# Loop registers set without a load, small matrices made by ScalarE, and the coupling matrix requested after the second gather has landed

## The diff under test

- Every loop register is set to 1 by an instruction of its own engine before the loop and is loaded from `again` at the end of the loop's body. The wait for `consts_set` moves to the two places that use those constants, late in the sweep.
- SyncE asks for the coupling when the second gather has landed (`gathered[1]`), where it went by an increment that GpSimd issues behind the second gather's instruction.
- ScalarE converts the drive chunks and the two halves of the coupling in another order.
- Sixteen of the scaled identities move from GpSimd to ScalarE, six into the second round and ten into the third. GpSimd makes its remaining three before the bridge, so that its part of `coup_half` comes right behind the bridge.
- One chunk of the reference sums moves from the third round to the fourth, and TensorE starts with 32 dummy matmuls in place of 24.

```diff
-WARM_UP = 24
-ASKED_FIRST = 1
+WARM_UP = 32
...
-            sp.wait_ge(gather_asked, 1)
+            sp.wait_ge(gathered[1], 16)
             for b, cs in sets:
                 sp.dma_start(coup[:, cs], coupling[:, cs]).then_inc(coup_loaded[b], 16)
...
+            drive_in_half(0)
+            drive_in_half(1)
+            couple_in_brief(*sets[0])
+            drive_in_half(2)
             for r in range(ROUNDS_ON_PATH):
                 act.wait_ge(pair_ready, r + 1)
                 a.activation(tanh_pair[:], pair[:, :, 1:], ACT.Tanh, scale=0.5).then_inc(tanh_pair_ready, 1)
+                if r == 0:
+                    couple_in_brief(*sets[1])
+                    drive_in_half(3)
...
                 if r == 0:
-                    for c in range(NC):
-                        drive_in_half(c)
...
                 if r == REFERENCE:
                     a.activation(tanh_ref[:], pair[:, :, 1:], ACT.Tanh, scale=0.5).then_inc(tanh_ref_ready, 1)
+                    for k in range(1, STAGES):
+                        scaled_eye(begin_eye[k - 1], BEGIN if k == 1 else -0.5 * BEGIN if k == 2 else -1.5 * BEGIN)
+                        scaled_eye(p_of_p[k - 1], P_STAGES[k - 1][0] - P_STAGES[k][0])
+                elif r == REFERENCE + 1:
+                    for k in range(1, STAGES):
+                        for i in range(k):
+                            scaled_eye(p_of_q[k - 1][i], P_STAGES[k - 1][1 + i] - P_STAGES[k][1 + i])
+                    for k in range(STAGES):
+                        e = scaled_eye(p_end_eye[k], P_HALF[k])
+                    e.then_inc(sweep_eyes_ready, 1)
...
                 elif r == 2:
-                    reference_sums(range(1, NC)).then_inc(ref_summed, 1)
+                    reference_sums(range(1, NC - 1))
                 else:
+                    reference_sums(range(NC - 1, NC)).then_inc(ref_summed, 1)
...
-            pe.wait_ge(consts_set, 2)
-            with pe.While(keep_on(pe)):
+            pe_on = pe.alloc_register("pe_on")
+            pe.reg_mov(pe_on, 1)
+            with pe.While(lambda: pe.snap(pe_on, min_val=0, max_val=1)):
...
+                pe.reg_load(pe_on, again[0:1, 0:1])
...
+            scaled_eye(minus_eye, -1.0)
+            scaled_eye(p_kept_eye, P_KEPT)
+            scaled_eye(p_rest_eye, P_REST).then_inc(sweep_eyes_ready, 1)
+
             pool.wait_ge(drive_half_ready, NC)
```

More of the change, by code:

```diff
@@ L237, in program @@
         consts_set, p_begun, y_stored, y_free = (sem(n) for n in ("consts_set", "p_begun", "y_stored", "y_free"))
-        gather_asked, bridged = (sem(n) for n in ("gather_asked", "bridged"))
+        bridged = sem("bridged")
         act_go, pe_go, sp_go = (sem(n) for n in ("act_go", "pe_go", "sp_go"))
@@ L291, in program @@
         sets = [(b, slice(b * NC // SETS, (b + 1) * NC // SETS)) for b in range(SETS)]
-        def keep_on(engine):
-            return lambda: engine.value_load(again[0:1, 0:1], min_val=0, max_val=1)
         def middle(array, first, count=CELLS):
@@ L327, in _ @@
             sp.sem_inc(y_stored, 16 * SETS)
-            sp.wait_ge(consts_set, 2)
-            with sp.While(keep_on(sp)):
+            sp_on = sp.alloc_register("sp_on")
+            sp.reg_mov(sp_on, 1)
+            with sp.While(lambda: sp.snap(sp_on, min_val=0, max_val=1)):
                 sp.sem_inc(sp_entered, 1)
@@ L341, in _ @@
                 sp.sem_inc(sp_go, -1)
+                sp.reg_load(sp_on, again[0:1, 0:1])
             sp.wait_ge(y_stored, 16 * SETS)
@@ L366, in drive_in_half, with couple_in_brief, scaled_eye @@
                 a.activation(drive_half[:, c], drive[:, c], ACT.Tanh, scale=1.0 / BOUND_DRIVE).then_inc(drive_half_ready, 1)
-            for b, cs in sets:
+            def couple_in_brief(b, cs):
                 act.wait_ge(coup_loaded[b], 16)
                 a.activation(coup_brief[:, cs], coup[:, cs], ACT.Copy).then_inc(brief_ready, 1)
+            def scaled_eye(to, scale):
+                return a.activation(to[:], eye[:], ACT.Copy, scale=float(scale))
+            drive_in_half(0)
+            drive_in_half(1)
+            couple_in_brief(*sets[0])
+            drive_in_half(2)
             for r in range(ROUNDS_ON_PATH):
@@ L411, in _ @@
             act.sem_inc(act_path, 1)
-            act.wait_ge(consts_set, 2)
-            with act.While(keep_on(act)):
+            act_on = act.alloc_register("act_on")
+            act.reg_mov(act_on, 1)
+            with act.While(lambda: act.snap(act_on, min_val=0, max_val=1)):
                 act.wait_ge(act_path, 1)
@@ L459, in _ @@
                 act.wait_ge(norm_step, 1)
+                act.wait_ge(consts_set, 2)
                 a.activation(fourth[:], norm_tmp[:], ACT.Square, accum_out=tally[:, 0:1]).then_inc(tallied, 1)
@@ L470, in _ @@
                 act.sem_inc(act_go, -1)
+                act.reg_load(act_on, again[0:1, 0:1])
         @block.tensor
@@ L577, in _ @@
                 base_of_reference(h)
-            pe.wait_ge(sweep_eyes_ready, 1)
-            pe.wait_ge(consts_set, 2)
-            with pe.While(keep_on(pe)):
+            pe.wait_ge(sweep_eyes_ready, 2)
+            pe_on = pe.alloc_register("pe_on")
+            pe.reg_mov(pe_on, 1)
+            with pe.While(lambda: pe.snap(pe_on, min_val=0, max_val=1)):
                 for k in range(STAGES):
@@ L625, in _ @@
                 pe.wait_ge(p_miss_ready, NB)
+                pe.wait_ge(share_eyes_ready, 1)
                 for j in range(CELL):
@@ L644, in _ @@
                 pe.wait_ge(steps_ready, 2)
-                pe.wait_ge(share_eyes_ready, 1)
                 for b, cs in sets:
@@ L683, in _ @@
             g.memset(in_cell[:, :, :, 0], 0.0)
-            g.memset(again[:], 1)
             g.memset(left[:], float(SWEEPS))
@@ L690, in _ @@
                                      in_offset=bass.IndirectOffsetOnAxis(ap=row[:, c:c + 1], axis=0)).then_inc(gathered[c], 16)
-                if c == ASKED_FIRST:
-                    pool.sem_inc(gather_asked, 1)
             def scaled_eye(to, scale):
@@ L713, in _ @@
                 g.tensor_tensor(in_cell[:, :, :, j], in_cell[:, :, :, j - 1], drive_half[:, :, eighths(j - 1)], ALU.add).then_inc(bridged, 1)
[L715 to L724, removed]
             pool.wait_ge(coup_loaded[1], 16)
@@ L962, in _ @@
                 dve.wait_ge(growth_ready, NB)
+                dve.wait_ge(consts_set, 2)
                 v.tensor_tensor_scan(flat(change), flat(growth), flat(miss), 0.0, ALU.mult, ALU.add).then_inc(change_ready, 1)
```

## The program it belongs to

```python
# L0: interpolation at ix; x0 = floor(ix), i0, i1 = x0, x0 + 1, clipped
x = x + (w0[:, None, :] * v0 + w1[:, None, :] * v1)

# L1: DT = 0.01, 256 steps
def _derivative(q, p, drive, coupling, bias):
    i_couple = jnp.tanh(q) @ coupling.T
    dq = q - q ** 3 / 3.0 - p + drive + i_couple + bias
    dp = EPSILON * (q + ALPHA - BETA * p)
    return (dq, dp)
# _rk4_step: four stages of _derivative, then q and p clipped to +-20
(_, _), q_trace_tbn = jax.lax.scan(scan_fn, (q0, p0), drive_tbn)
x = x + q_trace
```

## The kernel as it stood

| what | before |
|---|---|
| time, median of 3 runs (lowest to highest) | 90.11 us (89.83 to 90.37) |
| the profiled execution's own time | 90.67 us |
| its span on the slowest core (core 2); all cores | 88.8 us; 85.7 to 88.8 us |
| busy: TensorE, VectorE, ScalarE, GpSimd | 64.0, 54.3, 35.6, 33.0 us |
| share of the chain that ended last: GpSimd, VectorE, TensorE, issue, DMA, ScalarE | 26%, 25%, 19%, 11%, 11%, 3% |
| `coup` and `near_rows`, median from issue to landing | 8.2 and 8.8 us |
| eight scaled identities on ScalarE (L360), together | 1.69 us |
| ScalarE idle before `tanh_pair` of the third and of the fourth round | 2.34 and 1.81 us |
| granted TensorE clock, 35 to 40, 40 to 45, 45 to 50, 50 to 55 us | 0.75, 0.94, 0.50, 0.88 |

### Its profile

One profiled execution on the slowest core, in us unless ns is written; L12 is line 12 of the kernel. 1 busy time (PEld: TensorE's weight loads), 2 busy tenths in 40 slices (PEclk: granted clock), 3 DMA queues, 4 the chain that ended last, 5 costly groups with the idle time before them and its releaser, 6 DMA issues.

```text
span 88.8 us, 1508 instructions; the slowest of 8 cores (85.7 to 88.8 us)
## 1 busy us (share of the span) xinstructions
PE 64.0 (72%) x508; PEld 43.5 (49%) x508; DVE 54.3 (61%) x142; ACT 35.6 (40%) x89; POOL 33.0 (37%) x89
## 2 busy tenths in 40 slices
PE   4999200059999998996069999999894649743940
PEld 4999100059736996661028464755262316523410
DVE  0618008960596889422037358399999999976750
ACT  6019904280134415090064549599870000650000
POOL 7478992019998898999600000000000000000000
PEclk9999995555558996599955599999999999965579
DMA  0499993000000000000000000000000000000033
GB/s 2 34 286 180 291 279 144 0 0 7 0 4 0 0 7 0 0 0 0 0 4 0 0 0 0 7 0 0 0 0 0 0 0 0 0 7 4 0 118 118
DMA packets 1480, 3.31 MB, mean 37 GB/s; under 512 B 320, under 2 KB 448, under 8 KB 1472
## 3 DMA queue, kind: packets, MB, share of 16 engines
q1 hardware_dynamic: 1152, 2.17, 9.9%
q0 software_dynamic: 320, 1.05, 3.8%
HBM read 2.69 MB, written 0.52 MB: 36 GB/s over the span
## 4 chain that ended last, share of the span: by engine, by line
POOL 26%; DVE 25%; PE 19%; issue 11%; DMA 11%; ACT 3%; POOLq 1%; DVEq 0%
DMA near_rows<-table,row 11%; POOL bridge L713 6%; PE bank L605 5%; PE bank L591 4%; POOL p_of_q L695 4%; DVE shift L904 3%; POOL p_end_eye L695 3%; DVE cubic L913 3%; DVE change L963 3%; PE bank L656 2%; POOL coup_half L726 2%; PE bank L610 2%; POOL p_of_p L695 2%; POOL begin_eye L695 2%; DVE drive L741 2%
## 5 line engine op out<-in xcount | busy, mean ns | idle before, releaser
L605 PEld LDWEIGHTS bank<-shift,coup_half 128*128 128x128 f16 x128 | 8.6, 107 | 5.0 <-issue 2.5
L605 PE MATMUL bank<-shift,coup_half 128*128 128x128 f16 x128 | 9.6, 235 | 0.2
L487 PE MATMUL bank<-drive_half,eighth_eye 128*128 128x32 f16 x32 | 2.6, 238 | 9.4 <-ACT drive_half L366 9.4
L479 PE MATMUL bank<-ones 128*128 128x128 f32 x48 | 8.3, 356 | 1.2 <-POOL ones L675 1.2
L479 PEld LDWEIGHTS bank<-ones 128*128 128x128 f32 x48 | 8.1, 269 | 1.2 <-POOL ones L675 1.2
L517 PE MATMUL bank<-drive,eye 128*128 128x512 f32 x8 | 6.0, 868 | 3.0 <-DVE q_end L741 3.0
L487 PEld LDWEIGHTS bank<-drive_half,eighth_eye 128*128 128x128 f16 x32 | 2.2, 126 | 9.5 <-issue 9.5
L591 PE MATMUL bank<-p,minus_eye 128*128 128x512 f32 x4 | 4.1, 1120 | 3.8 <-issue 3.8
L426 ACT ACTIVATE tanh_q<-point 128x512 f32<-128x512 f32 x6 | 3.7, 624 | 4.8 <-DVE point L934 3.4
L458 ACT ACTIVATE norm_tmp<-change 128x1024 f32<-128x1024 f32 x1 | 1.1, 1057 | 10.2 <-DVE change L963 10.2
L713 POOL TENSOR_TENSOR bridge<-bridge,drive_half 128x128 f16<-128x128 f16 x6 | 4.9, 821 | 0.5
(11 more groups left out here) (215 smaller groups left out, 168.5 us busy)
## 6 DMA issues: line engine op xcount, KB each, us to landing
coup<-coupling SPq DMA_DIRECT2D x2, 512.0 KB, 8.2
x_t<-x SPq DMA_DIRECT2D x2, 256.0 KB, 5.2
out<-y SPq DMA_DIRECT2D x2, 256.0 KB, 2.1
eye<-identity SPq DMA_DIRECT2D x1, 64.0 KB, 5.0
near_rows<-table,row POOLq DMA_INDIRECT x4, 8.8
small_t<-small SPq DMA_DIRECT2D x1, 4.0 KB, 2.0
```

Source lines behind the costliest of these rows:

```text
L479: t.matmul(unread, ones[:], ones[:], start=True, stop=True)
L487: t.matmul(of_drive[:, c], eighth_eye[:], drive_half[:, c, eighths(j)], start=c == j == 0, stop=c == NC - 1 and j == L - 1)
L605: m = t.matmul(into[:, c], coup_half[:, j, P * c:P * (c + 1)], shift[:, h, j], start=False, stop=c == j == NC - 1, skip_group_check=k > 0)
```

## Expected

Bounds: the gathers' landing, with the coupling on the same DMA engines, and GpSimd's list ahead of the loop. Sum: 90.1 - 3.8 - 2.5 - 4.5 + 0.6 = 79.9, stated as 80.3 us, 8 in 10 for 77.8 to 83.5.

## Measured

Run time went down by 7.4%.

The changed kernel takes 83.3 us (median of four executions, 82.68 to 100.76) against 90.24 us for the kernel before, measured beside it. The ratio is 0.9257, with a 95% interval of 0.9157 to 0.9356: faster by 6.7 us. The ratio leaves out executions in which the cores of one half of the chip, or of both, were slower at a lower granted clock than usual, most plainly the one of 100.76 us (mean granted clocks of 0.54 to 0.64) and by a little the profiled one. Applied to 90.24 us the ratio gives 83.53 us, just beyond the upper end of the predicted range (83.5), and the gain is two thirds of the predicted one. Four further executions of the changed kernel took 83.9 to 85.04 us, so the time is rather above the range than in it.

What follows compares the result with a forecast made beforehand.

Steps and rivals of the forecast that it cites:

- Entry wait: At the loop entry, registers no longer wait for GpSimd, so TensorE goes on at about 41.5 us: 3.8 us saved.
- Full clock behind it: In the loop's first blocks, matmuls about halve if TensorE stays at the high clock: an estimated 2.5 us saved.
- Start: At the kernel's start, gathers without the coupling land near 8.5 us, first-round sums end near 17: 4.5 us saved.
- Added work: Ten identities on ScalarE in the third round and one reference chunk ahead of the fill: 0.6 us lost together.
- The other side: At the start, second gather lands no sooner, coupling takes 8.2 us, rounds start 5 us later: 92 us; slower 0.03.

## Looking back

### Why the prediction missed

**The main cause of the outcome.** Before, TensorE stood idle for 3.78 us ahead of the sweep loop: 2.28 us until GpSimd's last constant was made, and 1.50 us more, for which the profile names no wait, where its register is loaded from `again`. It then ran the loop's first stage at half clock, 6.7 us on the slowest core instead of 3.6. The change takes both away. With the new loop registers alone the kernel of before went from 90.35 to 84.01 us (ratio 0.9305), and with the identities alone moved off GpSimd from 90.03 to 84.06 us (0.9381), against 83.3 us (0.9257) for the whole change: each of the two edits takes away the same wait, and carries by itself all but 0.4 to 1.1 us of the gain by the ratios. The rest of the change is worth little: two variants of the changed kernel measured beside the one with the registers alone took 83.13 and 82.67 us, 0.9 and 1.3 us less.

**Entry wait, 3.8 us: right.** It was read as idle time of TensorE that ended with GpSimd's list, and it is gone to the last tenth. In the trace after, the loop's first matmul starts at 40.38 us, when the one before it ends.

**Full clock behind it, 2.5 us: right in kind, and somewhat low.** The first stage took 3.57 us where it took 6.7, so 3.1 us. With the wait kept and 1.7 us of dummy matmuls in it, the first stage took 4.3 us on seven of the eight cores, which ties the half clock to the idle time; the eighth fell to half clock after all, and the kernel's time only went from 90.03 to 89.26 us. The Trainium skill, page "TensorE: Matmul & The Clock Gate", section "What's actually happening", says that the granted clock follows how busy TensorE has lately been and takes one of two values. The traces agree: stretches of 2 us lie at 0.50 or 1.00, or pass from one to the other.

**Start, 4.5 us: this step failed, in its mechanism and its size.** The step said that gathers free of the coupling would bring all that follows forward, since the coupling would land only a little later than before. The gathers did land early (first blend at 9.1 us, not 13.55). But the coupling's first half landed only at 15.4 us, its two conversions ended at 16.5 and 17.95 us, where 15.6 was forecast for the second, and the first round began at 16.71 us, just 0.45 us sooner than before. The first round's sums ended at 18.8 us (forecast 17, before 22.5), but VectorE, busy with coup_half, took them only at 20.2 us; TensorE's drive sums ended at 23.3 us (forecast 22, before 27.0). With the coupling asked for as before, in the changed kernel, the time was 83.13 us, no worse. What gain there is shows up between the first and the second tanh_pair, the functions that open a round: 9.1 us before, 6.6 us after, and 6.6 to 7.2 us over the cores with either order of the requests. Before, ScalarE converted the drive only after the first round's functions, and TensorE's sums of the drive's cells had to wait for it; after, three chunks are converted earlier. That this order brought the gain is argued from the traces; it was not run alone. By the second to fourth rounds the lead was 3.0 us on the slowest cores, not 4.5, and at the loop 1.07 us.

**Added work, 0.6 us: this step failed too.** Of the 3.0 us of lead at the fourth tanh_pair (30.04 against 33.05 us), 1.07 us were left at the loop (40.38 against 41.45): 1.9 us were given back, three times what was reckoned. Of the missing gain the start's 1.5 us and these 1.3 us are about equal parts. ScalarE's ten identities took little, for tanh_pair came 0.1 us late. One chunk of the reference sums was moved into the fourth round, right ahead of the fill, the matmuls that spread the cells' values over all steps. The prediction's 0.6 us, less 0.3 us for the identities, leave it 0.3 us; it takes 0.86 us at full clock and took 1.66 us at half clock here, and cut the lead to 2.0 us. Then the fill itself ran at half clock for 4.86 us, where 3.71 us stood before. With this chunk put back alone the kernel took 81.89 us: 1.7 us faster than the change by the ratios, and 0.8 to 1.2 us faster than the two kernels measured beside it that have the chunk in the fourth round.

**The clock in the fill, which the prediction left out.** Two cores of the profiled execution of the changed kernel do the same matmuls at the same times, to 0.02 us, from 23.7 to 31 us. Then the clock parts them. Windows of core 3 and of core 0, granted clock third from the end:

```profile
26.00:30.00 4.00, 4.00 (x50) 3.86 (x47) 3.41 (x11) 3.09 (x14) 3.79 (x6) 1.00 0.03 6
30.00:32.00 2.00, 1.75 (x29) 1.59 (x28) 1.90 (x8) 1.40 (x6) 1.80 (x5) 1.00 0.00 0
32.00:34.00 2.00, 2.00 (x15) 1.26 (x13) 1.20 (x5) 0.94 (x3) 0.00 (x0) 1.00 0.00 0
34.00:36.00 2.00, 2.00 (x14) 1.37 (x12) 0.98 (x2) 1.92 (x6) 0.00 (x0) 1.00 0.00 0
```

```profile
26.00:30.00 4.00, 4.00 (x50) 3.86 (x47) 3.40 (x11) 3.08 (x14) 3.79 (x6) 1.00 0.02 6
30.00:32.00 2.00, 1.75 (x25) 1.59 (x23) 1.90 (x9) 1.41 (x6) 1.81 (x5) 0.70 0.00 0
32.00:34.00 2.00, 2.00 (x8) 1.18 (x8) 1.21 (x5) 0.28 (x1) 0.00 (x0) 0.50 0.00 0
34.00:36.00 2.00, 2.00 (x9) 1.35 (x8) 0.00 (x0) 0.58 (x2) 0.00 (x0) 0.50 0.00 0
```

The chain of core 3 from the chunk (L544) over the fill to the loop (L612):

```profile
31.16 0.86 PE bank L544 x8
32.02 0.46 PE bank L524 x2
...
34.55 0.87 PE bank L518 x6
...
37.14 0.86 PE bank L612 x2
```

Core 3 is through with the chunk in 0.86 us and with the fill in 2.53 us, reaches the loop at 37.14 us and ends with a span of 77.5 us; core 0 needs 1.66 and 4.86 us, reaches it at 40.38 and ends at 80.8 us. So 3.2 us hang on the clock in this stretch alone. The same spread stands in the changed kernel with the old register loads, where the way from the fourth tanh_pair to the loop took 6.9 to 10.2 us over the cores; with the chunk back in the third round it took 7.9 to 8.6 us. The time is that of the slowest of eight cores, so it is the unlucky one that counts. Had all cores gone as core 3 did, the time would by estimate have been 82.68 - 3.3 = 79.4 us, within the predicted range. That also makes the leads above, which are read between the slowest cores, no measure of the edits alone: over the eight cores' medians the fourth tanh_pair came 1.7 us sooner (30.0 against 31.7 us) and TensorE was ready for the loop 2.0 us sooner (38.6 against 40.6), so that on the median core nothing was given back. The profiled execution was moreover the quickest of the four (82.68 us against a median of 83.3).

**The other side.** The fear that the second gather would land no earlier, and push the coupling back by 5 us, did not come true: it had landed when SyncE asked for the coupling at 9.8 us, and the coupling's first half was there 5.7 us later, not 8.2.

### What to carry to other kernels

When an engine waits at a barrier for the end of another's list of work, look at what it needs of that list: setting a loop's register without memory, or shortening the list, each gave some 6 us here, and the second remedy then gave nothing. Follow an earlier start along the chain to where it is wanted, and ask at each step which wait ends last once the first has gone: here a transfer moved behind another only changed which of the two was waited for. Price TensorE's work on the chain at both clocks, take the slowest core's for the time, and don't move small matmuls onto the chain ahead of a long stretch to fill a gap of uncertain size.

### What the runs showed of the hardware

- Two cores with the same matmuls at the same times from 23.7 us on were granted different clocks from about 31 us on (1.00 and 0.70 at 30 to 32 us, then 1.00 and 0.50). Why is open; they had differed earlier, at 14 to 18 us (0.68 and 0.50) and 22 to 26 us (0.96 and 0.76). The Trainium skill, page "TensorE: Matmul & The Clock Gate", section "What's actually happening", says that where a kernel's matmuls cross from one level to the other varies from run to run. Here it varied from core to core of one execution, with spans of 77.5 to 80.8 us at mean clocks of 0.912 to 0.819.
- Before, SyncE's request for the coupling hung on an increment that stands behind the second gather in GpSimd's program, and yet went out at 3.44 us, before the first gather's instruction began at 3.65 us. That increment did not hold the coupling back behind the gathers: the first rows were blended at 13.55 us with it, and at 9.11 us when SyncE waited for the second gather's landing.
- The load of the loop register, 1.50 us of issue on the chain before, cost nothing on the chain when GpSimd had ended 10 us before and TensorE was still busy with earlier matmuls: with the identities alone moved, the loop's first matmul followed the one ahead of it without a gap (at 41.99 us, when that one ended).
- A 128x128 scaled identity (f16 from f32) took GpSimd 0.53 us and ScalarE 0.29 us, one every 0.20 us when in a row. The Trainium skill, page "Perfetto Trace Analysis", section "Optimizing GPSIMD Operations", advises to put work on another engine than GpSimd where possible; here the trace agrees.
- VectorE's scan for p_sum took 0.80 us in the second round, while GpSimd added up the bridge, and 0.43 us in the third. That the bridge caused it was not tried.
